# Differences of two chunks' lora rows on GpSimd in place of a second router pass on TensorE

## The chip, the cores and the metric

One Trainium2 chip, eight cores. Each core runs the same program on its own 1,024 of the 8,192 token rows. The metric is the device time of the slowest core, in microseconds, the median of several runs.

## What is computed

A block of two layers with residuals: `x = x + xattn(layernorm(x), ctx)`, and `x = x + ffn(layernorm(x))`. The feed-forward part is cut here to what matters:

```python
def _mole(x, W, b, A, Bm, Rw):
    gates = softmax(einsum('bsd,de->bse', x, Rw))
    base = einsum('bsd,dh->bsh', x, W) + b
    z = einsum('bsd,edr->ebsr', x, A)
    zg = z * transpose(gates, (2, 0, 1))[..., None]
    lora = einsum('ebsr,erh->bsh', zg, Bm)
    return base + (1.0 / R) * lora
h = relu(_mole(x, W1, b1, A1, B1, R1))      # 512 -> 2048
return _mole(h, W2, b2, A2, B2, R2)          # 2048 -> 512
```

There are three experts of rank 8, so a chunk of 128 hidden columns gets, beside its base product, a small product of 24 gated values and a bias row with the rows of B1 ("the lora rows").

## The kernel before

Float32 values are split into a high part (fp32r) and a low part, and each product is taken as three: high x high, high x low, low x high. For the lora rows this split lies on the partitions: `b1s` has three stacks of 32 partitions (high, low, high again), and the gated token values `zsT` have (high, high, low), so one pass of TensorE over 96 partitions does all three.

A core holds two tiles of 512 tokens. Attention comes first, then the feed-forward part, whose steady periods begin near 197 us. The 16 chunks of hidden columns are taken in eight pairs p = 0 to 7. For each pair and two tiles there are four blocks, C11 and C21 (first tile, even and odd chunk) and C12 and C22 (second tile, even and odd chunk). From pair 1 on the four blocks are made by a Strassen-like scheme of seven products instead of eight (`p1` to `p7`, each six matmuls, L735), on sums of weights that GpSimd makes (`w1_sum`, L1952, four instructions a pair) and sums of tokens made once. VectorE adds the partial results (`u2`, `u3`, `u4`, `result`, all L1568). In this scheme C12's sum takes its values from another block: the lora product of C22, which lies in the chain of sums, also reaches C12. So for C12 the kernel adds the lora product of the even chunk and takes away that of the odd chunk, with a second pass (L755) whose token rows `zsT1_minus` are negated once by ScalarE.

The second layer, `f2(p, t, s)` (L897 for pairs 0 to 6, L892 for the last), multiplies the hidden chunks of pair p with W2 for tile t and sub-tile s of 128 tokens, in twelve matmuls of 270 columns; VectorE adds each into `xrow` (`add_y`, L1686, semaphore `y2_added`), and `f2` waits for the add of two steps before, since two banks alternate. Hidden values are split by ScalarE (`relu`, L1228) and VectorE (`relu`, L1622); weights by ScalarE (`w1_high`, `w2_high`, L1023) and VectorE (`w1_low`, `w2_low`, L1338).

The order on every engine is written out by hand. TensorE's in one period, iteration p of its loop, is `p1 p5 f2(0,0) p2 f2(0,1) p7 p6 f1_lora(C22) f2(0,2) p4 f2(0,3) f2(1,0) f2(1,1) p3 f2(1,2) f2(1,3)`, the products for pair p + 1 and `f2` for pair p. The two passes for C12 stand at the end of `p3(p + 1)`, ahead of `f2(p, 1, 2)`. VectorE's in the same period ends with:

```python
w2_low(p + 1); w1_low(p + 2, ORDER[1])
add_y(p, 1, 0); result(p + 1, C21); relu(p + 1, C21)
add_y(p, 1, 1); result(p + 1, C12)
w1_low(p + 2, ORDER[2]); relu(p + 1, C22); relu(p + 1, C12)
add_y(p, 1, 2); w1_low(p + 2, ORDER[3]); add_y(p, 1, 3)
```

The `w1_low` steps fall away where p + 2 is no pair, in iteration 6. SP issues the loads: W1 of pair p after C12 of pair p - 2 is full and after W2's load of the pair before. GpSimd's list after attention is `w1_sum(1)`, work on the second tile's tokens, `w1_sum(2)`, and `w1_sum(p)` for p = 3 to 7, each as its weights land.

Of the kernel before, what the change touches and what calls it, by code (L numbers as in the profile page):

```python
# [13 lines left out]
F32 = mybir.dt.float32  # L14
F32R = mybir.dt.float32r
BF16 = mybir.dt.bfloat16
I32 = mybir.dt.int32
ALU = mybir.AluOpType
# [3 lines left out]
P = 128  # L22
# [14 lines left out]
TILE = 512  # L37
# [8 lines left out]
Q = 32  # L46
ARW = 2 * Q + 2
STACK = 3 * Q
# [8 lines left out]
C11, C21, C12, C22 = range(4)  # L57
PAIRS = FC // 2
# [6 lines left out]
def raw(ap):  # L65

    return ap.bitcast(F32)
# [158 lines left out]
def build(nc, xT, x, ctx, mask, Wq, Wk, Wv, Wo, Wf, AR12, Bb, out):  # L226
    with ExitStack() as stack:
        def sem(name):
            return stack.enter_context(nc.semaphore(name))
# [5 lines left out]
        mem = Memory(nc)  # L235
# [20 lines left out]
        b1s = mem.place("b1s", [STACK, F], F32R)  # L256
# [6 lines left out]
        xn_at = mem.at  # L263
# [62 lines left out]
        xrow1 = mem.over(xrow1_at, "xrow1", [P, SUB, DZ], F32)  # L326
        zsT1 = mem.over(zsT1_at, "zsT1", [STACK, TILE], F32R)
        zsT1_minus = mem.over(xn_at, "zsT1_minus", [STACK, TILE], F32R)
        xops = mem.over(xops_at, "xops", [P, 2, 5, 2, TILE], F32R)
        xops_raw = mem.over(xops_at, "xops_raw", [P, 2, 5, 2, TILE], F32)  # L330
        w1s = [mem.over(w1_at[i], f"w1s_{i}", [P, 2, 7, 2 * P], F32R) for i in range(2)]
# [11 lines left out]
        zsT = (zsT0, zsT1)  # L343
# [23 lines left out]
        def result_bank(p, block):  # L367
            if p == 0:
                return {C11: b_bank, C21: a_bank, C12: d_bank, C22: e_bank}[block]
            return {C11: a_bank, C21: b_bank, C12: d_bank, C22: e_bank}[block]  # L370
# [21 lines left out]
        w1_hi, w1_lo, w1_sums = sem("w1_hi"), sem("w1_lo"), sem("w1_sums")  # L392
# [5 lines left out]
        xop34_hi, xop34_lo = sem("xop34_hi"), sem("xop34_lo")  # L398
        z_summed = sem("z_summed")
        part_full, part_kept, minus_copied = sem("part_full"), sem("part_kept"), sem("minus_copied")  # L400
        p6_full, p7_full = sem("p6_full"), sem("p7_full")
        u2_done, u3_done, u4_done = sem("u2_done"), sem("u3_done"), sem("u4_done")
        c_full = [sem(f"c_full{i}") for i in range(4)]
# [48 lines left out]
        def nth_z(layer, t):  # L452
            return layer * TILES + t + 1
# [13 lines left out]
        def subs(t, s):  # L467
            return t * SUB + s + 1
# [17 lines left out]
        with nc.Block() as block:  # L486
# [73 lines left out]
            def _(pe):  # L560
# [32 lines left out]
                def products(a):  # L593

                    if a[0] == "K":
                        return [(wk[:, a[1], i, c, :], ctxT[:, j, c, :]) for c in range(C) for i, j in PARTS], 2 * P
                    if a[0] == "Q":
                        _, t, g = a[:3]
                        return [(wq[:, g, i, c, :], xnT[:, j, c, :]) for c in range(C) for i, j in PARTS], TILE
                    if a[0] == "V":  # L600
                        cols = slice(a[1] * P, (a[1] + 1) * P)
                        return [(ctxT[:, i, c, cols], wv[:, j, c, :]) for c in range(C) for i, j in PARTS], D
                    if a[0] == "Y":
                        _, t, s, _ = a
                        return [(oT[:, i, c, s * P:(s + 1) * P], wo[:, j, c, :]) for c in range(C) for i, j in PARTS], D
                    _, t, g = a[:3]
                    return [(vals[:, i, g, h, :], pT[:, g % 2, j, h, :]) for h in range(HG) for i, j in PARTS] + \
                           [(vals_left[:, i, g, :], pT_left[:, g % 2, j, :]) for i, j in PARTS], TILE
# [137 lines left out]
                def f1_lora(p, block):  # L746

                    t, j = block // 2, 2 * p + block % 2
                    place = result_bank(p, block)
                    if p == 0:  # L750
                        pe.wait_ge(zs_copied, nth_z(0, t))
                        pe.wait_ge(wlo["lora"], LORA)
                    if block == C12 and p > 0:
                        pe.wait_ge(minus_copied, 1)
                        pe.matmul(place[:, :], b1s[:, (j + 1) * P:(j + 2) * P], zsT1_minus[:, :],  # L755
                                  start=False, stop=False)
                    pe.matmul(place[:, :], b1s[:, j * P:(j + 1) * P], zsT[t][:, :],  # L757
                              start=False, stop=True).then_inc(c_full[block], 1)

                def first_of(i):  # L760

# [35 lines left out]
                def p2(p):  # L797

                    pe.wait_ge(part_kept, p + 2)
                    product(a_bank, w_op(p, A12), x_half(1), True)  # L800
                    f1_lora(p, C11)
# [29 lines left out]
                def p4(p):  # L831

                    pe.wait_ge(u2_done, p)
                    if p == 1:
                        pe.wait_ge(xop34_lo, SUB)
                    w_ready(p, A22)
                    product(result_bank(p, C21), w_op(p, A22), x_op(T4), True)
                    f1_lora(p, C21)

                def p3(p):  # L840

                    pe.wait_ge(u3_done, p)
                    if p == 1:
                        pe.wait_ge(lo["X"], subs(1, SUB - 1))
                    w_ready(p, S4)
                    product(result_bank(p, C12), w_op(p, S4), x_op(B22), True)
                    f1_lora(p, C12)
# [147 lines left out]
                p = PAIRS - 1  # L995
# [837 lines left out]
            def _(pool):  # L1833
                def power(i, s, n):

                    pool.wait_ge(var_done, n)
                    nc.gpsimd.tensor_tensor(rstd[:, i, s:s + 1], var_eps[:, i, s:s + 1], minus_half[:, :], ALU.pow).then_inc(rstd_done, 1)
# [106 lines left out]
                def w1_sum(p):  # L1944

                    own = w1s_raw[p % 2][:, LO, :, :]
                    pool.wait_ge(w1_loaded[p % 2], (p + 1) // 2 * 16)
                    for n, (to, one, two_, op) in enumerate(((S1, S3, A22, ALU.add), (S3, A11, S3, ALU.subtract),
                                                             (S2, S1, A11, ALU.subtract), (S4, A12, S2, ALU.subtract))):
                        if n:  # L1950
                            pool.wait_ge(w1_sums, 4 * (p - 1) + n)
                        nc.gpsimd.tensor_tensor(own[:, to, :], own[:, one, :], own[:, two_, :],  # L1952
                                                op).then_inc(w1_sums, 1)

                def x_ops(s):
# [5 lines left out]
                    nc.gpsimd.tensor_tensor(xops_raw[:, LO, T4, :, cols], x0_turned[:, s, 2:4, :],  # L1961
                                            xops_raw[:, LO, T2, :, cols], ALU.subtract).then_inc(x_pooled, 1)

                w1_sum(1)
                power(TILES + 1, 0, ATT_VARS + subs(1, 0))
                power(TILES + 1, 1, ATT_VARS + subs(1, 1))
# [6 lines left out]
                w1_sum(2)  # L1973
                for p in range(3, PAIRS):
                    w1_sum(p)


# [59 lines left out]
```

## Time and profile before

| | us |
|---|---|
| device time, runs shown | 357.59, 357.11, 357.10 (median 357.11) |
| span of the profiled execution, slowest core (5) | 355.5 |
| spans of the eight cores | 352.4 to 355.5 |
| TensorE matmul busy | 338.2 (95%) |
| VectorE, ScalarE, GpSimd busy | 266.2, 183.2, 128.4 |

The span runs from the first to the last instruction of the program; a device time holds what lies around it as well, and the device time of the profiled execution itself is not listed apart from the runs shown. The span is 1.6 us below their median. TensorE's matmuls overlap in this profile (a matmul is shown longer than the distance to the next), so the worth of one is read from the distances between starts.

### The profile page before, as it was taken

How to read it: one execution, taken by the hardware profiler on the slowest of the kernel's cores; microseconds unless marked ns; L12 is line 12 of the kernel's file. 1: busy time of each engine (PE TensorE's matmuls, PEld its weight loads, DVE VectorE, ACT ScalarE, POOL GpSimd, SP SyncE). 2: the span in 40 equal slices, each digit the busy share in tenths (PEclk: the TensorE clock that was granted, in tenths of full speed). 3: DMA queues.
4: the chain of work that ended last, by engine and by line, in shares of the span. 5: the costliest groups of instructions: out<-in, count | busy, mean ns of one | idle time of the engine just before them, and what ended most of it. 6: DMA issues, size and time to landing. Idle time of an engine off the chain costs nothing.

```text
span 355.5 us, 5982 instructions; the slowest of 8 cores (352.4 to 355.5 us)
## 1 busy us (share of the span) xinstructions
PE 338.2 (95%) x1931; PEld 292.8 (82%) x1931; DVE 266.2 (75%) x713; ACT 183.2 (52%) x509; POOL 128.4 (36%) x160
## 2 busy tenths in 40 slices
PE   5869999999999999999999999999999999999996
PEld 5758887778888777878668999899898998999874
DVE  3978789998979995468878669396585775856746
ACT  2847999999987898256734032222331333221120
POOL 9147977777764666046500400300302003000000
PEclk9889999999999999999999999999999999999999
DMA  6992707300003012106001000304004021020006
GB/s 147 256 281 68 167 14 242 114 2 0 3 1 123 1 42 78 59 1 185 2 0 29 32 2 4 119 0 124 0 2 121 2 78 44 2 64 2 0 2 236
DMA packets 14703, 23.56 MB, mean 66 GB/s; under 512 B 3568, under 2 KB 5872, under 8 KB 14192
## 3 DMA queue, kind: packets, MB, share of 16 engines
q1 hardware_dynamic: 14672, 23.17, 21.9%
q8 instruction: 16, 0.26, 0.3%
q14 instruction: 15, 0.12, 0.1%
HBM read 20.28 MB, written 2.10 MB: 63 GB/s over the span
## 4 chain that ended last, share of the span: by engine, by line
PE 74%; DVE 11%; DMA 4%; ACT 4%; POOL 3%; issue 2%; SPq 2%; DVEq 0%; POOLq 0%; ACTq 0%
PE banks L897 23%; PE banks L735 22%; PE banks L664 15%; DVE probs L1508 4%; DMA wk_raw<-Wk 4%; PE banks L892 3%; PE banks L577 2%; PE banks L757 2%; PE banks L587 2%; DVE pT L1338 2%; ACT probs L1127 1%; PE banks L707 1%; SPq L494 1%; DVE xrow L1686 1%; POOL wk L1845 1%
## 5 line engine op out<-in xcount | busy, mean ns | idle before, releaser
L897 PEld LDWEIGHTS banks<-w2s,hid 128*128 128x128 f32 x576 | 76.4, 189 | 2.6
L897 PE MATMUL banks<-w2s,hid 128*128 128x270 f32 x576 | 77.7, 289 | 0.0
L1228 ACT ACTIVATE hid<-hid_raw 128x512 fp32r<-128x512 f32 x32 | 20.2, 633 | 93.9 <-DVE hid_raw L1568 93.9
L1952 POOL TENSOR_TENSOR w_raw<-w_raw 128x256 f32<-128x256 f32 x28 | 24.2, 865 | 116.0 <-DMA w_raw<-Wf 114.3
L1686 DVE TENSOR_TENSOR xrow<-banks,xrow 128x540 f32<-128x540 f32 (+1 forms) x64 | 45.0, 709 | 19.1 <-PE banks L897 18.4
L1127 ACT ACTIVATE probs<-probs,neg_top 128x154 f32<-128x154 f32 x128 | 52.5, 418 | 3.1 <-DVE neg_top L1508 3.0
L735 PE MATMUL banks<-xops,w1s 128*128 128x512 f32 x210 | 53.0, 393 | 0.0
L735 PEld LDWEIGHTS banks<-xops,w1s 128*128 128x128 f32 x210 | 38.3, 188 | 7.7 <-DVE hid_raw L1568 0.5
L1508 DVE CUSTOM_DVE_ANT_0 probs<-banks,bias,rstd 128x154 f32<-128x154 f32 x128 | 40.6, 373 | 4.4 <-PE banks L577 2.9
L1906 POOL TENSOR_TENSOR normed<-probs,inv_total 128x512 f32<-128x512 f32 x32 | 33.4, 1043 | 21.9 <-DVE inv_total L1517 21.7
L577 PE MATMUL banks<-keys,qT 128*128 128x308 f32 x128 | 27.6, 326 | 4.5 <-DVE qT L1338 2.7
L1622 DVE SCALAR_TENSOR_TENSOR hid<-hid_raw,hid 128x512 fp32r<-128x512 f32 x32 | 23.4, 745 | 9.9 <-ACT hid L1228 9.8
L577 PEld LDWEIGHTS banks<-keys,qT 128*128 128x128 f32 x128 | 20.8, 193 | 11.0 <-DVE neg_top L1508 5.0
L1568 DVE TENSOR_TENSOR hid_raw<-banks,sum 128x512 f32<-128x512 f32 x32 | 21.9, 683 | 6.3 <-PE banks L757 6.2
L664 PE MATMUL banks<-pT,vals 128*128 128x512 f32 x96 | 24.6, 400 | 0.5 <-DVE pT L1338 0.5
L664 PE MATMUL banks<-xnT,wq 128*128 128x512 f32 x96 | 25.0, 404 | 0.0
L1127 ACT ACTIVATION_READ_ACCUMULATOR probs<-probs,neg_top 128x1 f32 x128 | 24.9, 195 | 0.0
L1338 DVE TENSOR_TENSOR pT<-banks,pT 128x512 fp32r<-128x512 f32 x32 | 21.8, 682 | 3.0 <-ACT pT L1023 2.8
L1568 DVE TENSOR_TENSOR sum<-banks,sum 128x512 f32<-128x512 f32 x21 | 14.3, 683 | 12.2 <-PE banks L735 12.2
L664 PE MATMUL banks<-wo,oT 128*128 128x512 f32 x96 | 23.3, 395 | 0.0
L735 PE MATMUL banks<-xnT,w1s 128*128 128x512 f32 x84 | 22.0, 397 | 1.1 <-ACT sum L1023 0.7
L664 PEld LDWEIGHTS banks<-pT,vals 128*128 128x128 f32 x96 | 17.4, 188 | 4.4 <-DVE pT L1338 0.9
(155 smaller groups left out, 603.7 us busy)
## 6 DMA issues: line engine op xcount, KB each, us to landing
w_raw<-Wf SPq DMA_DIRECT2D x16, 512.0 KB, 4.1
out<-xrow SPq DMA_DIRECT2D x8, 256.0 KB, 2.2
wq_raw<-Wq SPq DMA_DIRECT2D x4, 256.0 KB, 12.2
wk_raw<-Wk SPq DMA_DIRECT2D x4, 256.0 KB, 11.5
xT_raw<-xT SPq DMA_DIRECT2D x4, 256.0 KB, 8.1
xrow<-x SPq DMA_DIRECT2D x4, 256.0 KB, 12.3
wv_raw<-Wv SPq DMA_DIRECT2D x1, 1024.0 KB, 15.6
xT_raw<-xT SPq DMA_DIRECT2D x1, 1024.0 KB, 5.9
```

What stands on the lines that cost most here:

```text
L577: last = pe.matmul(score_bank[p][:, 0:PAIR], qT[:, g % 2, p, s * P:(s + 1) * P], keys[:, g, p, j, :], start=(j == HI), stop=(j == LO))
L664: last = pe.matmul(place[:, 0:cols], *pairs[n], start=(n == 0), stop=(n == len(pairs) - 1))
L735: last = pe.matmul(place[:, :], weights(i, c), moving(k, c), start=(start and n == 0), stop=(read and n == 5))
L897: done = pe.matmul(y_place(p, t, s)[:, half, 0:DZ // 2], rows, w2(p, i, b)[:, cols], start=(i == 0 and m == 0), stop=(i == 1 and m == 2))
L1127: last = nc.scalar.activation(own, own, ACT.Exp, bias=neg_top[:, u % DEPTH, h:h + 1], scale=-1.0, accum_out=total[:, u % DEPTH, h:h + 1])
L1338: return nc.vector.tensor_tensor(place, whole, raw(high), ALU.subtract)
L1508: last = nc.vector.tensor_tensor_reduce(out=probs[:, u % DEPTH, h, :], in0=score_bank[h // 2][:, cols], in1=bias[:, t, s, :], scale=rstd[: ...
L1568: nc.vector.tensor_tensor(place[:, :], psum[:, :], other[:, :], ALU.add).then_inc(done, 1)
L1622: nc.vector.scalar_tensor_tensor(out=hid(p, block)[:, LO, :], in0=whole(p, block), scalar=0.0, in1=raw(hid(p, block)[:, HI, :]), op0=ALU.m ...
L1686: nc.vector.tensor_tensor(rows, psum, rows, ALU.add).then_inc(y2_added, 1)
L1906: nc.gpsimd.tensor_tensor(own[:, 0:HG * P].rearrange("p (h k) -> p h k", h=HG), probs[:, u % DEPTH, :, 0:P], inv.to_broadcast([P, HG, P]), ...
L1952: nc.gpsimd.tensor_tensor(own[:, to, :], own[:, one, :], own[:, two_, :], op).then_inc(w1_sums, 1)
```

## The change

For pairs 2 to 7, C12 gets one pass instead of two. The rows of the odd chunk are subtracted from those of the even chunk on GpSimd, both parts together, and the difference is split again into a high part (stacks 0 and 2) and a low part (stack 1). The six blocks of rows that result lie in `b1d`, in space that the token work no longer uses. Pair 1 keeps its two passes. TensorE's wait on `minus_copied` becomes for these pairs one on `b_step`, which counts six steps for each pair. The group for pair p - 1 stands behind `w1_sum(p)` on GpSimd, that for pair 7 at the very end.

```diff
+        b1d_at = xn_at + TILE * 4
+        b1d = mem.over(b1d_at, "b1d", [STACK, PAIRS - 2, P], F32R)
+        b_apart = mem.over(b1d_at + (PAIRS - 2) * P * 4, "b_apart", [Q, P], F32)
+        b_low = mem.over(b1d_at + (PAIRS - 1) * P * 4, "b_low", [Q, P], F32)
...
+        B_STEPS = 6
...
-                    if block == C12 and p > 0:
+                    rows = b1s[:, j * P:(j + 1) * P]
+                    if block == C12 and p > 1:
+                        pe.wait_ge(b_step, B_STEPS * (p - 1))
+                        rows = b1d[:, p - 2, :]
+                    elif block == C12 and p == 1:
                         pe.wait_ge(minus_copied, 1)
                         pe.matmul(place[:, :], b1s[:, (j + 1) * P:(j + 2) * P], zsT1_minus[:, :],
                                   start=False, stop=False)
-                    pe.matmul(place[:, :], b1s[:, j * P:(j + 1) * P], zsT[t][:, :],
-                              start=False, stop=True).then_inc(c_full[block], 1)
+                    pe.matmul(place[:, :], rows, zsT[t][:, :], start=False, stop=True).then_inc(c_full[block], 1)
...
+                def rows_apart(p):
+                    even, odd = (slice((2 * p + j) * P, (2 * p + j + 1) * P) for j in range(2))
+                    def after(k):
+                        pool.wait_ge(b_step, B_STEPS * (p - 2) + k)
+                    pool.wait_ge(w1_sums, 4 * (p if p == PAIRS - 1 else p + 1))
+                    if p > 2:
+                        after(0)
+                    nc.gpsimd.tensor_tensor(b_apart[:, :], raw(b1s[0:Q, even]), raw(b1s[0:Q, odd]),
+                                            ALU.subtract).then_inc(b_step, 1)
+                    after(1)
+                    nc.gpsimd.tensor_tensor(b_low[:, :], raw(b1s[Q:2 * Q, even]), raw(b1s[Q:2 * Q, odd]),
+                                            ALU.subtract).then_inc(b_step, 1)
+                    after(2)
+                    nc.gpsimd.tensor_tensor(b_apart[:, :], b_apart[:, :], b_low[:, :], ALU.add).then_inc(b_step, 1)
+                    after(3)
+                    nc.gpsimd.tensor_copy(b1d[0:Q, p - 2, :], b_apart[:, :]).then_inc(b_step, 1)
+                    after(4)
+                    nc.gpsimd.tensor_copy(b1d[2 * Q:STACK, p - 2, :], b_apart[:, :]).then_inc(b_step, 1)
+                    after(5)
+                    nc.gpsimd.tensor_tensor(b1d[Q:2 * Q, p - 2, :], b_apart[:, :], raw(b1d[0:Q, p - 2, :]),
+                                            ALU.subtract).then_inc(b_step, 1)
+                    after(6)
...
                 for p in range(3, PAIRS):
                     w1_sum(p)
+                    rows_apart(p - 1)
+                rows_apart(PAIRS - 1)
```

## Rows read from the trace of the kernel before

**Rows 1.** The page: its head, and the busy line with share and instructions.

```profile
span 355.5 us, 5982 instructions; the slowest of 8 cores (352.4 to 355.5 us)
...
PE 338.2 (95%) x1931; PEld 292.8 (82%) x1931; DVE 266.2 (75%) x713; ACT 183.2 (52%) x509; POOL 128.4 (36%) x160
```

**Rows 2.** Stretches of one period, first and last of five.

```profile
core 5: us, PE busy (x) PEld busy (x) DVE busy (x) ACT busy (x) POOL busy (x), PEclk, DMA share, GB/s
217.10:240.10 23.00, 23.00 (x145) 20.98 (x144) 15.86 (x25) 6.22 (x12) 3.27 (x4) 1.00 0.15 48
...
309.10:332.10 23.00, 23.00 (x145) 20.98 (x144) 14.69 (x24) 5.30 (x10) 0.00 (x0) 1.00 0.09 25
```

**Rows 3.** Waits, 212 to 336 us: who waited, total, times, longest.

```profile
PEld banks L892 <- DVE xrow L1686: 0.2, 1, 0.2
```

**Rows 4.** Timeline of TensorE's loads at C12 of pair 3: start, length.

```profile
239.86 0.19 PEld L755 LDWEIGHTS banks<-zsT_minus,b1s 96*128 96x128 f32 x1
240.09 0.19 PEld L757 LDWEIGHTS banks<-zsT,b1s 96*128 96x128 f32 x1
240.32 0.19 PEld L897 LDWEIGHTS banks<-w2s,hid 128*128 128x128 f32 x1
```

**Rows 5.** Timeline, VectorE's add and TensorE's thirteenth load, pairs 2 and 3.

```profile
218.01 0.71 DVE L1686 TENSOR_TENSOR xrow<-banks,xrow 128x540 f32<-128x540 f32 x1
...
218.94 0.19 PEld L897 LDWEIGHTS banks<-w2s,hid 128*128 128x128 f32 x1
...
240.99 0.71 DVE L1686 TENSOR_TENSOR xrow<-banks,xrow 128x540 f32<-128x540 f32 x1
...
241.95 0.19 PEld L897 LDWEIGHTS banks<-w2s,hid 128*128 128x128 f32 x1
```

**Rows 6.** Timeline around 62 us, a load released by VectorE.

```profile
61.90 0.68 DVE L1338 TENSOR_TENSOR pT_left<-banks,pT_left 128x512 fp32r<-128x512 f32 x1
...
62.63 0.14 PEld L590 LDWEIGHTS banks<-ident,normed 128*128 128x128 f32 x1 [0.51 <-DVE pT_left L1338]
```

**Rows 7.** Timeline of TensorE's loads, start of the last pair's second layer.

```profile
335.76 0.30 PEld L892 LDWEIGHTS banks<-w2s,hid 128*128 128x128 f32 x2 [0.24 <-DVE xrow L1686]
```

**Rows 8.** Timeline, VectorE and ScalarE ahead of that load.

```profile
331.77 0.69 DVE L1622 SCALAR_TENSOR_TENSOR hid<-hid_raw,hid 128x512 fp32r<-128x512 f32 x1 [0.70 <-ACT hid L1228]
...
333.01 0.68 DVE L1568 TENSOR_TENSOR hid_raw<-banks,sum 128x512 f32<-128x512 f32 x1
333.60 1.47 DVE L1622 SCALAR_TENSOR_TENSOR hid<-hid_raw,hid 128x512 fp32r<-128x512 f32 x2
335.00 1.51 DVE L1686 TENSOR_TENSOR xrow<-banks,xrow 128x540 f32<-128x540 f32 x2
...
333.72 0.63 ACT L1228 ACTIVATE hid<-hid_raw 128x512 fp32r<-128x512 f32 x1 [1.99 <-DVE hid_raw L1568]
```

**Rows 9.** Timeline of VectorE, 228 to 236 us.

```profile
228.06 0.98 DVE L1622 SCALAR_TENSOR_TENSOR hid<-hid_raw,hid 128x512 fp32r<-128x512 f32 x1 [0.70 <-ACT hid L1228]
...
231.02 0.69 DVE L1568 TENSOR_TENSOR sum<-banks,sum 128x512 f32<-128x512 f32 x1 [1.98 <-PE banks L735]
...
234.67 0.68 DVE L1338 TENSOR_TENSOR w1s<-w_raw,w1s 128x512 fp32r<-128x512 f32 x1
235.87 0.72 DVE L1686 TENSOR_TENSOR xrow<-banks,xrow 128x540 f32<-128x540 f32 x1 [0.52 <-PE banks L897]
```

**Rows 10.** GpSimd instructions by tile (min/median/max ns), timeline and form (busy, mean ns).

```profile
L1952 POOL TENSOR_TENSOR w_raw<-w_raw x28: 728/742/1174, 150.4 to 297.8; 128x256 f32<-128x256 f32 x28
...
30.36 0.36 POOL L1908 TENSOR_TENSOR normed<-probs,inv_total 128x104 f32<-128x104 f32 x1
...
L1884 POOL CAST keys<-k_parts 32x308 fp32r<-32x308 f32 x4 | 2.2, 562 | 0.3
```

**Rows 11.** Timeline of GpSimd, first and last of five weight sums.

```profile
196.97 4.10 POOL L1952 TENSOR_TENSOR w_raw<-w_raw 128x256 f32<-128x256 f32 x4 [20.53 <-DMA w_raw<-Wf]
...
295.36 3.52 POOL L1952 TENSOR_TENSOR w_raw<-w_raw 128x256 f32<-128x256 f32 x4 [18.93 <-DMA w_raw<-Wf]
```

**Rows 12.** Timeline of VectorE, W2's low parts in iteration 5.

```profile
305.52 1.34 DVE L1338 TENSOR_TENSOR w2s<-w_raw,w2s 128x540 fp32r<-128x540 f32 x2
```

More of the change, by code:

```diff
@@ L400, in build @@
         part_full, part_kept, minus_copied = sem("part_full"), sem("part_kept"), sem("minus_copied")
+        b_step = sem("b_step")
+        B_STEPS = 6
         p6_full, p7_full = sem("p6_full"), sem("p7_full")
```

## The prediction

> **What bounds the kernel now.** I read the page first, then the cores, the stages, the waits, and last the single loads around the removed pass. In the page the reader is to see TensorE busy for 95% of the span, and cores that lie 3.1 us apart [rows 1]. The view by stretches shows that stage: from 217.1 to 332.1 us it repeats every 23.00 us, TensorE is busy for all of each, VectorE for 15.8, GpSimd for 3.3, at full granted clock [rows 2]. The view of waits over the same stretch has one single wait of TensorE, 0.2 us, on VectorE's xrow [rows 3]. So TensorE's instruction stream sets the time, and an instruction taken out of it is worth its spacing, as long as VectorE, whose results TensorE waits for, doesn't become late. That second condition is what I looked at most closely.
>
> **What is removed.** For p = 2 to 7, one pass of TensorE (a weight load of 96x128 and a matmul over 512 columns): six loads and six matmuls. The load of the minus pass starts at 239.86 us, the plus pass's at 240.09, the next at 240.32 [rows 4]. So one pass takes 0.231 us of the stream (the 0.39 us of its matmul overlaps its neighbours). Six are 6 x 0.231 = 1.39 us. That is the upper end, if nothing else is late.
>
> **What comes late in its place, pairs 2 to 6.** After C12's passes, TensorE runs f2(p-1,1,2) and f2(p-1,1,3), twelve loads each. f2(..,1,3) waits for y2_added of (..,1,1), which VectorE adds in L1686. That add hangs on ScalarE's relu of C21 and on VectorE's own order, both fed by work ahead of the removed pass (its last wait for TensorE before it is at 235.87 us [rows 9]); so it does not move. In pair 2 the add ends at 218.01 + 0.71 = 218.72, and the thirteenth load starts at 218.94; in pair 3 it ends at 241.70, the load starts at 241.95 [rows 5]. The unrounded distances are 0.22 and 0.25 us, and pairs 4 and 6 repeat the first, pair 5 the second, on every core. With the pass gone, TensorE wants that load 0.231 us earlier: 0.01 us ahead of the add's end in pairs 2, 4, 6, and 0.02 behind it in 3 and 5. How soon a load can start after the release: L590 starts at 62.63 after an instruction of VectorE that ended at 61.90 + 0.68 = 62.58, so 0.05 us [rows 6]. The load is then late by 0.065 us in three pairs and by 0.03 in two. A little of that is spare: after a wait, two loads in 0.30 us at 0.19 each start 0.11 us apart [rows 7], while the loads of L897 follow each other every 0.126 us, so about 0.016 us is hidden. The loss is 3 x 0.048 + 2 x 0.014 = 0.17 us. Between the bounds (nothing lost; 0.065 + 0.05 us for a second semaphore ahead of the load, five times, 0.58 us) I take 0.17, since the rows give the release itself. Gain of the five pairs: 5 x 0.231 - 0.17 = 0.98 us.
>
> **The last pair, p = 7.** There TensorE already waits. The load of L892 at 335.76 stood idle for 0.24 us until VectorE's add at 335.00 ended, at 335.71 [rows 7, 8]. That add (y2_added of (6,1,2)) ends a chain without a gap: VectorE's relu of C21 at 331.77 (which waits for ScalarE's), the add of (6,1,1), C12's result, two more relus (the second held by ScalarE's relu at 333.72), the add [rows 8]. C12's result at 333.01 stands right behind the add before it, not behind TensorE. The start of the chain at 331.77 owes nothing to the removed pass, whose plus half starts after it. So the load at 335.76 stays where it is, and the wait grows from 0.24 to 0.47: this pass is worth nothing, and everything after it keeps its distance. Bounds: 0 and 0.231; I take 0.
>
> **Other waits of TensorE behind the pass.** f2(p,0,0) and f2(p,0,1) need the next two adds and stand behind two or more further products, p2 needs a copy of ScalarE that follows TensorE itself; the view of waits names none of them [rows 3]. SP's loads of W2 and then W1 start after f2(..,1,3) ends, so they move with TensorE. The minus copy is still made once, for p = 1, unchanged.
>
> **What is added: 36 GpSimd instructions**, six for each pair, each behind the one before by a semaphore, on 32 partitions and 128 columns. The trace has no such form. Nearest: 128x256 in 0.74 us and 128x104 in 0.36, so 0.0025 us a column, or 0.42 at 128; a copy 32x308 took 0.56 in the mean [rows 10]. The semaphore between two adds 0.07 (the sums of 0.74 start 0.81 apart). Four subtractions or additions at 0.49 and two copies, at less than half the copied columns, at about 0.4: 2.8 us a group; bounds 6 x 0.36 = 2.2 and 6 x 0.81 = 4.9 us. A group follows the W1 sums, five fours of which the first ends at 201.07 and the last at 298.88, with 229.64, 252.65 and 276.43 between [rows 11], so it ends by 204, 232.5, 255.5, 279.3 and 301.7, the seventh pair's at 304.5. They are due at 217, 240, 263, 286, 309 and 332: over 6 us spare each at my price, over 5 at the upper one. TensorE's new wait is thus met; behind it would stand the whole TensorE stream, a microsecond for a microsecond. GpSimd has nothing else to do after the sums (it waits 19 us for the next weights), so the group delays nothing on its own queue.
>
> **What GpSimd does to VectorE.** An instruction of VectorE that reads two operands from SBUF is longer when GpSimd works: L1622 took 0.98 us at 228.06, during the sums, against 0.69 at 331.77 [rows 8, 9]. In pairs 3 to 5 the group of 2.8 us lies between 229.64 and 232.5, in which VectorE idles until 231.02 and then reads PSUM until 234.67. The first W1 low part at 234.67 would be met only by a group over 5 us, and 0.52 us of idle follows it [rows 9]. The last two groups run back to back, 298.88 to about 304.8; they meet that pair's first low part (234.67 of pair 3, three periods of 23.00 on: 303.7), 0.3 us that the idle behind it absorbs, and end ahead of the W2 parts at 305.52 [rows 12]. At the upper price they end at 308.6, and three two-operand instructions of the chain up to the add of (5,1,1) are longer by some 0.3 us each: 0.9 us lost, once. I take 0 for this and keep 0.9 as a bound. Of this the Trainium skill, SBUF — State Buffer, section "SBUF: two separate sides", says that GpSimd and a VectorE instruction with two SBUF inputs take a shared port pair as an exclusive lock, the later one blocking fully. By that rule, the trace agrees (0.98 against 0.69); it speaks against putting this work on GpSimd wherever such instructions of VectorE stand in the chain, and would make the 0.9 us real if the groups reach 305.52.
>
> **Sum.** 0.98 + 0 - 0 = 0.98 us off the profiled span of 355.5, so 354.5. The runs' device times are 357.11 in the median (357.10 to 357.59), 1.6 us above that span; the difference stays, so 357.11 - 0.98 = 356.1 us, 0.28% faster.
>
> **Rivals.**
> (a) All six passes are gained: VectorE's adds come in time and the last wait has slack I don't see. For it: 0.01 us of one side or the other decides five pairs. Against it: the idle load at 335.76. 357.1 - 1.39 = 355.7, or 355.95 with the last pair alone absorbed. Chance 0.13.
> (b) VectorE takes back much of it: the load waits 0.1 us longer than the release at L590 shows (five times, 0.5 us), or the last groups' lock costs 0.3 to 0.9 us once. 356.4 to 357.0. Chance 0.24.
> (c) Slower: the GpSimd steps take over 1.1 us each, so that every group reaches from the sums into the low parts at 234.67 to 238.4 (5 us and more behind the sums). Then three two-operand instructions in VectorE's chain are longer by 0.3 us each in five pairs, 4.5 us, and the gain of 1.0 is overrun: 357.1 + 3.5 = 360.6; it decides from about 0.2 us a pair. Against it: 0.49 us a step where 1.1 is wanted. Chance 0.05.
> (d) The new wait stands: a group is late for its pass. It needs 10 us for six steps. With anything else unforeseen, 0.03, at 358.
> The forecast, 355.9 to 356.4, has 0.55.
>
> **How the numbers follow.** 0.2% (0.71 us, so 356.40 and 357.82) is about what a measurement of this kernel tells from no change. Faster: nearly all of the forecast and of (a), a little of (b): 0.67. Same: 0.26. Slower: 0.07. The range 355.6 to 356.9 holds the forecast, (a) and most of (b).
>
> **What would show it.** Period 22.77 to 22.83 us instead of 23.00 for five pairs; an idle load of 0.03 to 0.07 us at the thirteenth L897 behind C12; the L892 load idle for about 0.47 us on VectorE; GpSimd groups of 2.2 to 4.9 us; no wait of TensorE on GpSimd; L1622 and the low parts as long as before outside the sums. Wrong if the period is 23.0, if the L892 wait is still 0.24, or if VectorE's W2 parts in pair 6 are over 0.72 us.

## The result and the profile after

Eight runs of the changed kernel had a median of 355.82 us (355.09 to 356.37), eight of the kernel before 357.10 (356.60 to 357.67). The ratio is 0.9970, its 95% interval 0.9959 to 0.9982: 1.07 us faster, between 0.64 and 1.46, where 0.98 was forecast (the two medians lie 1.28 apart, within the same interval). So the time alone tells the forecast neither from rival (a), 1.39 us, nor from the mild end of (b); the traces below have to do that. The profiled execution took 356.37 us and has a span of 354.6 on core 1. The rows of this part are those of core 5, so that they can be held against those of before, and of cores 1 and 6 where said.

The page, here that of core 1, has 15.6 us more of GpSimd for 36 more instructions, and six matmuls less [rows 1]:

```profile
span 354.6 us, 6016 instructions; the slowest of 8 cores (350.2 to 354.6 us)
PE 337.9 (95%) x1925; PEld 292.7 (83%) x1925; DVE 266.8 (75%) x713; ACT 183.3 (52%) x509; POOL 144.0 (41%) x196
```

The stretches from the load of C12's pass in pair 2 to that in pair 3, and from there to pair 4. What was 23.00 us each [rows 2] is 22.82 and 22.78, still with TensorE busy throughout and at full granted clock:

```profile
core 5: us, PE busy (x) PEld busy (x) DVE busy (x) ACT busy (x) POOL busy (x), PEclk, DMA share, GB/s
215.54:238.36 22.82, 22.82 (x143) 20.84 (x142) 15.68 (x25) 6.23 (x12) 5.66 (x10) 1.00 0.15 48
238.36:261.14 22.78, 22.78 (x144) 20.81 (x142) 15.56 (x25) 6.19 (x12) 5.66 (x10) 1.00 0.16 48
```

TensorE's loads and VectorE's adds behind C12 of pairs 2 and 3, in the timeline [rows 4, 5]. One load of the difference rows stands where two loads stood:

```profile
216.70 0.71 DVE L1696 TENSOR_TENSOR xrow<-banks,xrow 128x540 f32<-128x540 f32 x1
...
217.46 0.30 PEld L907 LDWEIGHTS banks<-w2s,hid 128*128 128x128 f32 x2
...
238.36 0.19 PEld L768 LDWEIGHTS banks<-zsT,b1d 96*128 96x128 f32 x1
238.60 3.22 PEld L907 LDWEIGHTS banks<-w2s,hid 128*128 128x128 f32 x24
...
239.50 0.71 DVE L1696 TENSOR_TENSOR xrow<-banks,xrow 128x540 f32<-128x540 f32 x1
...
240.26 0.30 PEld L907 LDWEIGHTS banks<-w2s,hid 128*128 128x128 f32 x2
```

The add of (1,1,1) ends at 216.70 + 0.71 = 217.41 and the thirteenth load starts at 217.46; in pair 3 it is 240.21 and 240.26. So the load now starts 0.05 us behind the add, the same distance as that of the load which VectorE released in the kernel before [rows 6], where it was 0.22 and 0.25 [rows 5]. Its distance to the load before is 0.20 us in pairs 2, 4, 6 and 0.155 in 3 and 5, against 0.125. The view of waits leaves out so short an idle time: these stalls can be seen in the timeline alone.

The first load of the last pair's second layer, and the adds ahead of it [rows 7, 8]. Its idle time grew from 0.24 to 0.47 us, as TensorE came 0.23 earlier and the add did not:

```profile
332.74 1.34 DVE L1696 TENSOR_TENSOR xrow<-banks,xrow 128x540 f32<-128x540 f32 x2
...
333.50 0.76 PEld L902 LDWEIGHTS banks<-w2s,hid 128*128 128x128 f32 x4 [0.47 <-DVE xrow L1696]
```

GpSimd's groups, from the timeline of core 1. Six steps take 2.74 us, started 0.53 (subtractions, additions) and 0.35 us (copies) apart; 2.8 was forecast:

```profile
229.51 0.46 POOL L1985 TENSOR_TENSOR b_apart<-b1s 32x128 f32<-32x128 f32 x1
...
231.09 0.28 POOL L1993 CAST b1d<-b_apart 32x128 fp32r<-32x128 f32 x1
231.44 0.29 POOL L1995 CAST b1d<-b_apart 32x128 fp32r<-32x128 f32 x1
231.80 0.45 POOL L1997 TENSOR_TENSOR b1d<-b_apart,b1d 32x128 fp32r<-32x128 f32 x1
```

One thing differs between cores. On cores 6 and 7 the period that ends at pair 7 is 23.19 us and not 22.84. Core 6's timeline, VectorE, GpSimd and TensorE's thirteenth load there:

```profile
303.23 1.43 DVE L1348 TENSOR_TENSOR w2s<-w_raw,w2s 128x540 fp32r<-128x540 f32 x2
304.58 0.94 DVE L1348 TENSOR_TENSOR w1s<-w_raw,w1s 128x512 fp32r<-128x512 f32 x1
...
301.47 0.93 POOL L1988 TENSOR_TENSOR b_low<-b1s 32x128 f32<-32x128 f32 x1
...
303.33 0.76 POOL L1995 CAST b1d<-b_apart 32x128 fp32r<-32x128 f32 x1
304.17 0.81 POOL L1997 TENSOR_TENSOR b1d<-b_apart,b1d 32x128 fp32r<-32x128 f32 x1
...
308.83 1.56 PEld L907 LDWEIGHTS banks<-w2s,hid 128*128 128x128 f32 x12 [0.36 <-DVE xrow L1696]
```

The last two groups run back to back on every core, but here the second is still at work when VectorE's W2 low parts start. GpSimd's last sums wait for the landing of their weights; they start 7.25 and 7.37 us after the first load of `p1` on cores 6 and 7, and 5.7 to 6.5 us after it on the other six. The copy takes 0.76 us and not 0.29, the low parts 1.43 and 0.94 us and not 1.34 and 0.68: 0.35 us later in all, and TensorE stands idle for 0.36. The other six cores were not far from it either. On core 5 the last group ends 0.11 us before the W2 parts start, on core 3 at the same moment, on the rest 0.5 to 0.8 us before. Core 5, GpSimd's last step and VectorE's W2 parts:

```profile
302.86 0.45 POOL L1997 TENSOR_TENSOR b1d<-b_apart,b1d 32x128 fp32r<-32x128 f32 x1
303.43 1.34 DVE L1348 TENSOR_TENSOR w2s<-w_raw,w2s 128x540 fp32r<-128x540 f32 x2
```

### The profile page after: what moved, and what is told of

Its sections match the earlier page's. It is cut to its first block, busy times and chain, and to the rows that moved or that the text cites. A ratio compares the mean times of both kernels' runs of the same rounds, so it can differ in the third digit from the quotient of the medians.

```text
span 354.6 us, 6016 instructions; the slowest of 8 cores (350.2 to 354.6 us)
## 1 busy us (share of the span) xinstructions
PE 337.9 (95%) x1925; PEld 292.7 (83%) x1925; DVE 266.8 (75%) x713; ACT 183.3 (52%) x509; POOL 144.0 (41%) x196
## 4 chain that ended last, share of the span: by engine, by line
PE 72%; DVE 13%; ACT 4%; POOL 3%; issue 3%; DMA 3%; SPq 0%; DVEq 0%; POOLq 0%; ACTq 0%
PE banks L741 21%; PE banks L907 21%; PE banks L670 15%; DVE probs L1518 4%; PE banks L902 3%; DMA xT_raw<-xT 3%; PE banks L583 3%; PE banks L768 2%; PE banks L593 2%; ACT probs L1137 1%; DVE xrow L1696 1%; DVE pT L1348 1%; PE banks L713 1%; DVE xnT L1348 1%; DVE keys L1348 1%
## 5 line engine op out<-in xcount | busy, mean ns | idle before, releaser
L1632 DVE SCALAR_TENSOR_TENSOR hid<-hid_raw,hid 128x512 fp32r<-128x512 f32 x32 | 23.8, 758 | 9.9 <-ACT hid L1238 9.8
L670 PE MATMUL banks<-wo,oT 128*128 128x512 f32 x96 | 23.3, 395 | 0.0
L670 PEld LDWEIGHTS banks<-xnT,wq 128*128 128x128 f32 x96 | 17.2, 188 | 4.6 <-issue 1.2
```

The costliest lines, as they stand in the source:

```text
L670: last = pe.matmul(place[:, 0:cols], *pairs[n], start=(n == 0), stop=(n == len(pairs) - 1))
L1632: nc.vector.scalar_tensor_tensor(out=hid(p, block)[:, LO, :], in0=whole(p, block), scalar=0.0, in1=raw(hid(p, block)[:, HI, :]), op0=ALU.m ...
```

## The experiments

The theory: a pass is worth 0.231 us of TensorE's stream, up to the point where f2(p,1,3) needs VectorE's add of (p,1,1); the last pair's pass is lost in the wait for the add of (6,1,2); GpSimd costs only where it works beside two-operand instructions of VectorE. The rivals: the groups slow VectorE everywhere; every pass counts; the waits come from elsewhere.

The times carry a noise of about half a microsecond. In the traces nearly all of the spread between cores lies ahead of the steady part: over these kernels the cores reach the first load of `p1` behind pair 2's pass at anything between 216 and 221 us, while what follows differs by 0.6 us at most between the cores of one kernel. So numbers of the traces stand beside each ratio: the period (mean of four, all eight cores, from that load to the same one a period later), what is left from that first load to the end (median of the eight cores), and core 5's idle time at the last pair's first load. The stretch to the end leaves out pair 2's own pass.

| kernel | ratio to before (95%) | period | to the end | last pair's first load idle |
|---|---|---|---|---|
| before | 1 | 23.00 | 135.09 | 0.24 |
| changed | 0.9970 (0.9959 to 0.9982) | 22.80 (22.82 with cores 6, 7) | 134.32 | 0.47 |
| groups only | 1.0002 (0.9988 to 1.0015) | 23.00 | 135.10 | 0.24 |
| not the last pair | 0.9985 (0.9970 to 0.9999) | 22.80 | 134.38 | 0.24 |
| adds earlier | 0.9959 (0.9944 to 0.9974) | 22.76 | 133.59 | none |
| groups late | 1.0035 (1.0018 to 1.0051) | 23.16 | 136.12 | 0.83 |
| no groups | 0.9957 (0.9938 to 0.9977) | 22.80 | 134.41 | 0.48 |
| new order alone | 0.9995 (0.9979 to 1.0011) | 23.00 | 134.81 | none |
| both passes out | 0.9976 (0.9961 to 0.9991) | 22.80 | 134.33 | 0.72 |
| both out, adds earlier | 0.9912 (0.9895 to 0.9929) | 22.53 | 132.46 | none |

**Groups only.**

```diff
-                    if block == C12 and p > 1:
+                    if False:
                         pe.wait_ge(b_step, B_STEPS * (p - 1))
                         rows = b1d[:, p - 2, :]
-                    elif block == C12 and p == 1:
+                    elif block == C12 and p > 0:
```

> The six GpSimd groups run as in the changed kernel, but TensorE keeps both passes of C12 in every pair and does not read them. Theory (a pass is worth 0.231 us of TensorE's stream, GpSimd's work is hidden): period 23.00 us in pairs 2 to 6, the wait at the last pair's first load 0.24 us, time 357.1, at most 0.2 more from cores on which the seventh pair's group meets W2's low parts in iteration 5. Rival (the groups slow VectorE in each pair, and the change gains net of that): period 23.05 or more, 357.4 to 358.

Ratio 1.0002; the stretch to the end is 135.10 against 135.09. On one core of eight (core 2) one period was 0.10 us longer, the one in which the last two groups run. The minus passes of pairs 2 to 7 on core 5, count, first and last start, in the view by tile: 115.0 us for five periods.

```profile
L766 PEld LDWEIGHTS banks<-zsT_minus,b1s x6: 187/188/188, 213.1 to 328.1; 96*128 96x128 f32 x6
```

So the groups do not slow VectorE in each period, and the first rival falls. The 0.1 us of core 2 is what the prediction named as the lock: W2's two low parts take 1.61 us there and not 1.34, and of these 0.27 us all but 0.10 go into the distance of 0.22 us that the add has in this order [rows 5]. The groups are free where they miss the low parts, or where the add has time to spare.

**Not the last pair.**

```diff
-                    if block == C12 and p > 1:
+                    if block == C12 and 1 < p < PAIRS - 1:
...
-                    elif block == C12 and p == 1:
+                    elif block == C12 and p in (1, PAIRS - 1):
...
-                rows_apart(PAIRS - 1)
```

> As the changed kernel, but pair 7 keeps its two passes and its group is left out. Theory (the last pair's pass is absorbed by TensorE's wait for VectorE's add): 355.8, equal to the changed kernel or up to 0.1 better, because no core meets the seventh group; the wait of the last pair's first load falls back from 0.47 to 0.24 us. Rival (each of six passes counts): 356.05, 0.23 above the changed kernel.

The idle time went back to 0.24 us, and the stretch to the end is 134.38 against 134.32: the pass of pair 7 is worth 0.06 us or less, not 0.23. The time came out above both expectations: the ratio of 0.9985 stands for 356.6 us (356.0 to 357.1), where 355.8 was expected and 356.05 by the rival. Its interval overlaps that of the changed kernel and can't settle a question of 0.23 us; the trace does. No core has the period of 23.19 here.

**Adds earlier.** Two edits of VectorE's order in the changed kernel:

```diff
                     w2_low(p + 1)
-                    if p + 2 < PAIRS:
-                        w1_low(p + 2, ORDER[1])
                     add_y(p, 1, 0)
                     result(p + 1, C21)
+                    if p + 2 < PAIRS:
+                        w1_low(p + 2, ORDER[1])
                     relu(p + 1, C21)
...
                     relu(p + 1, C22)
+                    if p + 2 == PAIRS:
+                        add_y(p, 1, 2)
                     relu(p + 1, C12)
-                    add_y(p, 1, 2)
+                    if p + 2 < PAIRS:
+                        add_y(p, 1, 2)
```

> The changed kernel with another order on VectorE: the second W1 low part moves from ahead of the add of (p,1,0) into the idle time behind C21's result, and in iteration 6 the add of (6,1,2) goes ahead of C12's relu. Theory (VectorE's adds are what TensorE waits for behind C12): thirteenth load no longer late, period 22.77 in all five pairs (0.2 us in all), the wait at the last pair's first load goes from 0.47 to 0, together 0.6 to 0.7 us: 355.1 to 355.2. Rival (the waits come from elsewhere, or the moved low part or relu is late in its turn): 355.8 or above.

VectorE's end of the period, timeline of core 5. The 0.70 us in which it waited for ScalarE's relu now holds the W1 low part (238.37), and the add (239.76 to 240.47) ends 0.6 us ahead of its load:

```profile
237.14 0.71 DVE L1696 TENSOR_TENSOR xrow<-banks,xrow 128x540 f32<-128x540 f32 x1
237.77 0.68 DVE L1578 TENSOR_TENSOR hid_raw<-banks,sum 128x512 f32<-128x512 f32 x1
238.37 0.68 DVE L1348 TENSOR_TENSOR w1s<-w_raw,w1s 128x512 fp32r<-128x512 f32 x1
239.15 0.69 DVE L1632 SCALAR_TENSOR_TENSOR hid<-hid_raw,hid 128x512 fp32r<-128x512 f32 x1
239.76 0.71 DVE L1696 TENSOR_TENSOR xrow<-banks,xrow 128x540 f32<-128x540 f32 x1
...
239.47 3.21 PEld L907 LDWEIGHTS banks<-w2s,hid 128*128 128x128 f32 x24
```

The periods are 22.77 and 22.75, one pass below 23.00. To the end it is 0.73 us less than in the changed kernel (0.6 to 0.7 expected), and less than in both kernels on every core. The ratio went only from 0.9970 to 0.9959, with intervals that overlap: in time this run is faster than the kernel before, and its lead over the changed kernel is not shown. On five cores the last group meets W2's low parts here too (one takes 0.98 us and not 0.71), and no period is longer for it: the add has 0.6 us to spare.

**Groups late.** One wait more in `rows_apart(p)`:

```diff
+                    pool.wait_ge(c_full[C21], p + 1)
                     if p > 2:
                         after(0)
```

> The changed kernel, but each group of GpSimd also waits until C21 of its own pair is full, so that it runs some 5 us later in the period, beside W1's and W2's low parts on VectorE. TensorE still gets its rows in time (about 3 us ahead). Theory (an instruction of VectorE with two SBUF operands and one of GpSimd block each other): the two W2 low parts and a W1 low part are longer by 0.2 to 0.5 us each, the add of (p,1,1) is later by 0.6 to 1.1 us, period 23.3 to 23.8, time 358 to 361. Rival (GpSimd beside VectorE costs next to nothing, as in the changed kernel's trace): 355.8.

Slower than before by 0.35% and than the changed kernel by 0.65%. The direction is the expected one, the size is below it: 358.5 us is at the low end of 358 to 361, and the period of 23.16 is under the 23.3 to 23.8 expected. Timeline of core 5, VectorE and then GpSimd:

```profile
234.72 0.78 DVE L1348 TENSOR_TENSOR w1s<-w_raw,w1s 128x512 fp32r<-128x512 f32 x1
235.92 0.72 DVE L1696 TENSOR_TENSOR xrow<-banks,xrow 128x540 f32<-128x540 f32 x1 [0.42 <-PE banks L907]
236.55 1.44 DVE L1348 TENSOR_TENSOR w2s<-w_raw,w2s 128x540 fp32r<-128x540 f32 x2
237.91 0.94 DVE L1348 TENSOR_TENSOR w1s<-w_raw,w1s 128x512 fp32r<-128x512 f32 x1
...
235.02 0.79 POOL L1989 TENSOR_TENSOR b_low<-b1s 32x128 f32<-32x128 f32 x1
...
236.75 0.67 POOL L1996 CAST b1d<-b_apart 32x128 fp32r<-32x128 f32 x1
237.50 0.81 POOL L1998 TENSOR_TENSOR b1d<-b_apart,b1d 32x128 fp32r<-32x128 f32 x1
```

The first low part is 0.10 us longer, and the idle time behind it shrinks from 0.52 to 0.42: it absorbs this, as the prediction said. The two W2 parts are longer by 0.10 together and the W1 part by 0.26 (0.68 before), and that 0.36 us goes one to one into the mean period (22.80 to 23.16). Expected were 0.2 to 0.5 us for each of the three. The rows show what VectorE waits for. The low parts end 0.57 us (237.42 and 237.99) and 0.54 us (238.31 and 238.85) behind the end of the GpSimd instruction that they met, and on core 6 of the changed kernel again 0.57 (304.09 and 304.66) and 0.54 (304.98 and 305.52); alone they take 0.68 to 0.71. So VectorE waits for the rest of one GpSimd instruction. These are 0.28 to 0.45 us long, those of the weight sums 0.74, which is the likely reason why the prediction's 0.3 us for each is too much here. Rival (c) is real as a mechanism, and where the groups stand decides the sign of this change.

**No groups.** The second pass of pairs 2 to 7 is left out, with nothing in its place, so C12 lacks the odd chunk's lora part.

```diff
-                        pe.wait_ge(b_step, B_STEPS * (p - 1))
-                        rows = b1d[:, p - 2, :]
+                        pass
...
-                    rows_apart(p - 1)
-                rows_apart(PAIRS - 1)
```

> The changed kernel without GpSimd's 36 instructions and without TensorE's wait for them; for pairs 2 to 7 the second pass is simply left out, so the odd chunk's lora rows are missing from C12. Theory (GpSimd's groups cost nothing but for the seventh pair's, where it meets VectorE's W2 low parts): periods 22.84, 22.77, 22.84, 22.77, 22.84 on all eight cores, none of 23.19; thirteenth load released by VectorE's add 0.05 us before, as in the changed kernel; 355.8. Rival (the groups, not VectorE's order, make the adds late): thirteenth load 0.126 us behind the twelfth, period 22.77 throughout.

From pass to pass the periods are 22.82 to 22.85 and 22.76 to 22.77 on all eight cores, none of 23.19. So the short stalls behind C12 have nothing to do with GpSimd, and the long ones on cores 6 and 7 come from it alone. The ratio, 0.9957, is lower than the changed kernel's within the noise; the stretch to the end is not (134.41 and 134.32). The passes of pairs 2 and 7 on core 5, 114.06 us for five periods:

```profile
214.65 0.19 PEld L767 LDWEIGHTS banks<-zsT,b1s 96*128 96x128 f32 x1
...
328.71 0.19 PEld L767 LDWEIGHTS banks<-zsT,b1s 96*128 96x128 f32 x1
```

**New order alone**, in the kernel before, the diff of "adds earlier".

> The kernel before (both passes everywhere, no GpSimd groups) with VectorE's new order alone: low part moved behind C21's result, add of (6,1,2) ahead of C12's relu. Theory (before the change VectorE was late at the last pair only): periods stay 23.00 and 22.99, the distance to the last pair's first load falls from 0.42 to 0.12 us, 0.30 us in all: 356.8. Rival (the new order brings by itself what it brought in the changed kernel): 356.4 and shorter periods.

Periods unchanged, the idle time at the last pair gone, 0.28 us less to the end (0.30 expected); the ratio of 0.9995 agrees, but can't show it by itself. So the same order is worth 0.28 us before the change and 0.73 after it: the difference of 0.45 is what the change gained on TensorE and lost to VectorE, 0.23 of it in the last pair and the rest in the periods.

**Both passes out.** In pairs 2 to 7 neither pass for C12 is made, so its lora part is missing; `p3`'s own product ends the block. GpSimd's groups are left out as in "no groups". The part of the edit on TensorE:

```diff
+                    if p > 1:
+                        product(result_bank(p, C12), w_op(p, S4), x_op(B22), True, True).then_inc(c_full[C12], 1)
+                        return
```

> Both lora passes of C12 left out for pairs 2 to 7, so these blocks lack their lora part; no GpSimd groups; VectorE's order as before the change. Theory (behind C12 TensorE runs on the time of VectorE's add (p,1,1), which does not hang on the passes): the second pass taken out is worth nothing, periods stay 22.84 and 22.77, the thirteenth load comes 0.05 us behind the add, 0.4 us behind the twelfth; the distance to the last pair's first load grows from 0.66 to 0.89 us; 355.8. Rival (each pass is worth its 0.23 us whatever VectorE does): periods of 22.54 to 22.61, 354.7.

A second pass less, and nothing gained: period 22.80, 134.33 to the end. TensorE's idle time grew by what was taken out. Its waits, core 5, 200 to 336 us (total, times, longest):

```profile
PEld banks L909 <- DVE xrow L1698: 1.2, 5, 0.2
PEld banks L904 <- DVE xrow L1698: 0.7, 1, 0.7
```

**Both out, adds earlier.** The same with the new order.

> Both lora passes of C12 left out for pairs 2 to 7 as in the run before, and VectorE's new order. Theory (with the adds 0.6 us earlier TensorE's own stream sets the time again): each pass is worth 0.23 us, periods 22.54 and 22.52, the last pair's first load 0.12 us behind the load before it; 1.4 us below the kernel with the new order and one pass (355.8 in the same sum as that one): 354.4. Rival (another wait of TensorE stands close behind this one): periods above 22.6.

Period 22.53 us, no wait of TensorE in the view of waits over the same stretch, and 0.9912 (four runs): with the adds early, both passes are worth their 0.23 us, in pair 7 too. Against "adds earlier" the stretch to the end is 1.13 us shorter, five passes of 0.23 (pairs 3 to 7); against "new order alone" it is 2.35 us shorter, ten passes of 0.235. This settles the theory from both sides. The second layer's first loads of pairs 2 and 7 on core 5 (112.67 us for five periods), and the last pair's, which no longer waits:

```profile
213.68 3.20 PEld L909 LDWEIGHTS banks<-w2s,hid 128*128 128x128 f32 x24
...
326.35 3.19 PEld L909 LDWEIGHTS banks<-w2s,hid 128*128 128x128 f32 x24
329.48 1.24 PEld L904 LDWEIGHTS banks<-w2s,hid 128*128 128x128 f32 x6
```

## Why the prediction was right, and where it was off

**One pass is 0.231 us.** Right. With the adds out of the way the first pass took 0.24 off the period (23.00 to 22.76) and the second 0.23 (to 22.53).

**What comes late in pairs 2 to 6.** Right in kind, place and size. The thirteenth load starts 0.05 us behind the add. From the first pass to the end of core 5 it was 138.65 us (216.86 to 355.51) and is 137.70 (215.54 to 353.24), 0.95 us less against 0.98 forecast. The loss to the add was 0.21 and not 0.17. On core 5 the loads are late by 0.073 us in three pairs and by 0.03 in two, 0.28 in all, where 0.255 was forecast; the loads behind make good about 0.07 of it, where 0.08 was forecast. That the measured 1.07 lies so near 0.98 is in part luck, since it is known to 0.4 us only; what confirms the forecast is the 0.95 of the trace.

**The last pair is worth nothing.** Right: idle 0.47 us as forecast, and giving that pair its two passes back changed the stretch to the end by 0.06.

**GpSimd's groups hidden, 2.8 us each.** Right for the size (2.74), and for the groups that stand alone behind their sums.

**No lock in iteration 5 (0 taken, 0.9 kept as a bound).** This step missed. It argued from core 5's times alone, by which the last group would end 0.7 us ahead of the W2 parts. There it ended 0.11 us ahead of them, and on two cores of eight, where the weights landed later in the period, it ended 1.75 us behind their start: 0.35 us lost there. The prediction's own sign of being wrong, a W2 part of over 0.72 us in pair 6, stands in the trace of these two cores (0.81 us). In the profiled execution it cost the time nothing, since these cores were not the last to end (core 1 was, at 354.6 against 353.6); what it cost in the other seven is not known. The price for each locked instruction, 0.3 us, was too high for such short instructions of GpSimd; the late groups showed 0.10 for two of them and 0.26 for the third. The Trainium skill's page SBUF — State Buffer, section "SBUF: two separate sides", calls this an exclusive lock held for the whole instruction, and the trace agrees on the way it works: the copy of 0.29 us took 0.76 when VectorE's low part was there first.

**The rivals.** (a), all six gained, is out (not the last pair, both passes out). (b), a longer release, is out; its second half, the lock of the last groups, is what happened on cores 6 and 7, with 0.35 us. (c) needs steps of 1.1 us as placed, but only a later start when the groups are placed 5 us later. (d), a late group, did not occur.

## What to carry to other kernels

An engine that is busy all the time can still stand on another one's schedule within a quarter of a microsecond: before an instruction is taken out of a full stream, read for each wait behind it how long its releaser had been done, and subtract. Where that margin is gone, the next gain lies in the releaser's order (here a low part moved into an idle 0.70 us), and not in taking more out. Work moved to GpSimd cost nothing here beside VectorE's sums and adds out of PSUM. Beside low parts, which read two operands from SBUF, it cost up to the rest of one GpSimd instruction each. Whether that reaches the time depends on the margin again: 0.35 us where the add had none, 0.10 where it had 0.22, nothing where it had 0.6. Look at every core for where the two meet, since landing times shift it by more than a microsecond.

## What the runs showed of the hardware

- From the end of VectorE's instruction to the start of the load it releases, 51 to 55 ns in every one of the 40 stalls behind C12 (five pairs, eight cores) of the changed kernel.
- On core 5 TensorE had no idle time over 0.1 us in these periods, and yet five removed passes gave 0.95 and not 1.16 us: stalls of 0.03 and 0.07 us, which could be seen in the timeline alone.
- VectorE's low parts ended 0.54 to 0.57 us behind the end of the GpSimd instruction that they had met, in four cases out of four shown above, where they take 0.68 to 0.71 us alone; GpSimd's own steps went from 0.29 to 0.76 and from 0.45 to 0.93 us beside them.
- GpSimd on 32 partitions x 128 columns: 0.45 us for a subtraction or addition, 0.28 for a copy to fp32r; on a semaphore between two, 0.07 more.
